# Two attention layers on one core: the shift by the row maxima made from operands of 128 columns

**Profiler page.** How to read it: one execution, slowest core, us unless ns; L and a number is a source line. 1 busy time by engine, 2 the same in 40 slices (tenths; PEclk the granted TensorE clock), 3 DMA queues, 4 the chain that set the end, 5 groups by cost and what they waited for, 6 DMA issues and landing times.

```text
span 3327.4 us, 51129 instructions
## 1 busy us (share of the span) xinstructions
PE 3194.1 (96%) x21580; PEld 2394.8 (72%) x21580; DVE 1659.3 (50%) x1864; ACT 1216.0 (37%) x1373; POOL 1080.8 (32%) x618
## 2 busy tenths in 40 slices
PE   8999999998999999999999999999999999999998
PEld 6875558886787556888678755688767865568876
DVE  4456645435435664443544566444354456644443
ACT  2345542133334553213333455321423255432142
POOL 0036760024004776003300477500430057750042
PEclk9999999999999999999999999999999999999999
DMA  3211013114321101311431110221143111021113
GB/s 121 99 26 33 20 38 111 39 34 125 118 89 33 29 17 38 111 44 31 150 116 64 34 29 17 66 92 39 32 152 108 64 36 33 14 94 61 39 33 111
DMA packets 167937, 211.09 MB, mean 63 GB/s; under 512 B 113569, under 2 KB 126113, under 8 KB 167713
## 3 DMA queue, kind: packets, MB, share of 16 engines
q1 hardware_dynamic: 167712, 207.82, 20.1%
HBM read 132.26 MB, written 50.33 MB: 55 GB/s over the span
## 4 chain that ended last, share of the span: by engine, by line
PE 77%; DVE 8%; issue 5%; SPq 3%; ACT 3%; POOL 3%; DMA 2%; ACTq 0%; POOLq 0%; DVEq 0%
PE score L1060 14%; PE score L1061 13%; PE score L1062 13%; PE lot L1218 9%; PE score L1183 8%; PE lot L1131 5%; PE lot L1134 3%; SPq L395 3%; PE score L1190 2%; DVE recip L851 2%; PE score L1196 2%; PE lot L1166 2%; DVE o_raw L857 2%; POOL acc L515 2%; DMA recip<-recip 1%
## 5 line engine op out<-in xcount | busy, mean ns | idle before, releaser
L515 POOL TENSOR_TENSOR acc<-acc,prob 128x1024 f32<-128x1024 f32 x288 | 705.9, 2451 | 179.6 <-ACT prob L687 153.2
L687 ACT ACTIVATE prob<-score 128x1024 f32<-128x1024 f32 (+3 forms) x576 | 516.7, 910 | 538.0 <-PE score L1196 253.1
L819 DVE TENSOR_REDUCE max_part<-lot 128x1 f32<-128x512 f32 x640 | 409.2, 681 | 182.7 <-PE lot L1134 182.7
L1060 PE MATMUL score<-a_hi,w_hi 128*128 128x512 f32 x1152 | 459.3, 399 | 18.0 <-DVE w_lo L747 6.2
L1218 PE MATMUL lot<-prob,v 128*64 128x512 f32 (+4 forms) x2496 | 468.5, 513 | 0.0
L1061 PE MATMUL score<-a_lo,w_hi 128*128 128x512 f32 x1152 | 450.7, 391 | 0.0
L1062 PE MATMUL score<-a_hi,w_lo 128*128 128x512 f32 x1152 | 449.9, 391 | 0.0
L515 POOL TENSOR_TENSOR acc<-prob 128x1024 f32<-128x1024 f32 x48 | 120.6, 2512 | 860.9 <-ACT prob L687 860.9
L1060 PE MATMUL score<-w_hi,a_hi 128*128 128x256 f32 x1152 | 336.5, 292 | 0.0
L1061 PE MATMUL score<-w_lo,a_hi 128*128 128x256 f32 x1152 | 325.5, 283 | 0.0
L1062 PE MATMUL score<-w_hi,a_lo 128*128 128x256 f32 x1152 | 325.1, 282 | 0.0
(11 more groups left out here) (104 smaller groups left out, 5424.4 us busy)
## 6 DMA issues: line engine op xcount, KB each, us to landing
raw<-weights SPq DMA_DIRECT2D x96, 768.0 KB, 4.5
g_mem<-g SPq DMA_DIRECT2D x24, 1024.0 KB, 4.6
xin<-x_t SPq DMA_DIRECT2D x24, 512.0 KB, 6.4
recip<-recip SPq DMA_DIRECT2D x384, 32.0 KB, 1.8
xr<-x_t SPq DMA_DIRECT2D x24, 512.0 KB, 5.4
x_mem<-xr SPq DMA_DIRECT2D x24, 512.0 KB, 7.3
recip<-recip SPq DMA_DIRECT2D x192, 64.0 KB, 2.0
xr<-x_mem SPq DMA_DIRECT2D x24, 512.0 KB, 7.0
```

Of the source, the lines that this page charges most:

```text
L515: nc.gpsimd.tensor_tensor(acc[:, :, a:b], with_, now, ALU.add).then_inc(added, 1)
L687: nc.scalar.activation(prob[:, ug % P_SLOTS, :, 0:b - a], score[:, u % 2, :, 0:b - a], ACT.Exp, scale=SCALE).then_inc(prob_ok, 1)
L819: nc.vector.reduce_max(max_part[:, t, part, h:h + 1], lot[:, (2 * n + h) % 3, :], AX.X)\
L1060: nc.tensor.matmul(out, w[0], a[0], start=first, stop=False)
```

**Timings so far.**

| | before |
|---|---|
| time, median of 3 runs | 3329.76 us (3327.59 to 3332.67) |
| the profiled execution's own time | 3329.15 us |
| its span in the profile | 3327.4 us |
| TensorE (PE) busy | 3194.1 us, 96% |
| VectorE (DVE) busy | 1659.3 us, 50% |
| ScalarE (ACT) busy | 1216.0 us, 37% |
| GpSimd (POOL) busy | 1080.8 us, 32% |
| granted TensorE clock, mean | 0.996 |

**Reference program.**

```python
def layer_0(x):                                   # x: [4, 1024, 768] as tokens
    n = _gn(x)
    q, k, v = heads(n @ Wq + bq), heads(n @ Wk + bk), heads(n @ Wv + bv)   # 12 heads of 64
    attn = q @ k.T / sqrt(64) + rel_bias_h + rel_bias_w   # biases from q and rel_h, rel_w
    return x + (softmax(attn) @ v) @ Wp + bp

def layer_1(x):
    n = _gn(x)
    q, k, v = split(n @ qkv_w.T)                  # 12 heads of 64
    # every token attends to the 7 x 7 window around it (clipped at the border)
    return x + (softmax(q @ k_window.T / sqrt(64)) @ v_window) @ out_w.T
```

**Modification.** The maxima of a pair are first written out by one instruction to 64 copies of each column (`widen`, ScalarE in layer 0, VectorE in layer 1), rounded to float32r. The matmuls of `shift` then take 128 columns of that tile as weights and a float32r identity, eight for each shift instead of sixteen in float32. In layer 0 the maxima of the next pair end two units sooner; the second part of a pair is normalised at unit 5 instead of 7, and the first part is inverted at unit 11 (12 in the first pair) instead of 10. The bias of a pair is prepared one unit sooner (`bias_first`). There are six buffers of probabilities instead of five. At the end of layer 1 the last sums are inverted before the pair in front is normalised, and at the end of both layers half of the last spread goes out on ScalarE's queue. The biases of pairs 3 to 5 and chunk 9 of the weights are loaded at other points, since their buffers moved.

```diff
 ORDER = (list(range(QT)), [0, 7, 1, 6, 2, 5, 3, 4])
-P_SLOTS = 5
+P_SLOTS = 6
 LAST = PAIRS - 1
-SET_OF = ([0, 3, 2, 0, 1, 2], [0, 1, 2, 0, 1, 2])
-SET_LOADS = [128 + 16, 64, 128, 64]
+SET_OF = ([0, 3, 2, 0, 3, 2], [0, 1, 2, 0, 1, 2])
+SET_LOADS = [128 + 16, 0, 128, 128]
 G_SLOTS = 3
...
-BEFORE = [1, 1, 0] + [1] * 7 + [0, 1, 1, 0, 1, 1]
+BEFORE = [1, 1, 0] + [1] * 9 + [0, 0, 1, 1]
 BEFORE_FIRST = [1] * 13 + [0, 1, 1]
...
          [2 + 9 * (k // 2) for k in range(PAIRS * QT - len(QK_MAX))])
-V_SHIFT = (98, 33)
+V_SHIFT = (110, 33)
+V_WIDE = (16, 24)
 V_GROUPS = VN * CT
...
+def recips_until(f, p, h):
+    return recips_before(f, p, h) + 1 + f % 2
 def columns_of(f, h):
...
     return before + SET_LOADS[0] if f % 2 else before + 64 * SET_OF[0][:p + 1].count(s)
+def max_of_layer_1(f, p):
+    return f // 2 * (2 + PAIRS) * QT + (2 + p + 1) * QT
...
     prob = m.put("prob", [128, P_SLOTS, 2, HALF], at=one)
-    acc = m.put("acc", [128, 2, TOKENS], at=one + 20 * KB)
+    acc = m.put("acc", [128, 2, TOKENS], at=one + 24 * KB)
+    max_wide = m.put("max_wide", [128, 4, 256], F32R, at=one + 40 * KB)
     sums4 = m.put("sums4", [128, 2, CHUNK], at=one + 44 * KB)
...
     rel_raw = m.put("rel_raw", [128, 128], at=three + 20 * KB)
+    ident_raw = m.put("ident_raw", [128, 128], at=three + 21 * KB)
+    v_wide = m.put("v_wide", [128, 4, CHANNELS], F32R, at=three + 12 * KB)
...
-    bias_at = [m.at, one + 28 * KB, one + 36 * KB, slot_at[1]]
+    bias_at = [m.at, one + 36 * KB, one + 32 * KB, slot_at[1]]
     m.at += 8 * KB
...
         b_hi_raw.append(m.put(f"b_hi_raw{s}", [128, TOKENS], at=at))
-        b_lo.append(m.put(f"b_lo{s}", [128, TOKENS], F32R, at=at + 4 * KB))
-        b_lo_raw.append(m.put(f"b_lo_raw{s}", [128, TOKENS], at=at + 4 * KB))
+        b_lo.append(s != 1 and m.put(f"b_lo{s}", [128, TOKENS], F32R, at=at + 4 * KB))
+        b_lo_raw.append(s != 1 and m.put(f"b_lo_raw{s}", [128, TOKENS], at=at + 4 * KB))
     onehot = m.put("onehot", [128, TOKENS], F32R)
-    ident = m.put("ident", [128, 128])
+    ident = m.put("ident", [128, 128], F32R)
     rel_hi = m.put("rel_hi", [128, 128], F32R)
...
         "turned", "b_first", "max_mm", "max_ok", "col_ok", "shift_mm"))
-    half_max_ok = sem("half_max_ok")
+    half_max_ok, wide_ok = sem("half_max_ok"), sem("wide_ok")
     shifted, b_hi_ok, b_lo_ok = sem("shifted"), sem("b_hi_ok"), sem("b_lo_ok")
...
+    def wide_at(p):
+        return max_wide[:, :, :] if p else v_wide[:, :, 2 * CHUNK:]
+    def widened(p):
+        return (wide_at(p).rearrange("p a (b r) -> p a b r", r=64),
+                max_col[:, p, :, :].rearrange("p (a b) h -> p a (b h)", b=2).unsqueeze(3)
+                .to_broadcast([128, 4, 4, 64]))
     def sums_bank(f, p, h):
...
-    N_SETUP = 5
+    def spread_at(f, p, h, n, k):
+        a = 64 * (n // 2) + 32 * k
+        if f % 2 == 0:
+            b = h * HALF + n % 2 * CHUNK
+            return recip[a:a + 32, p, b:b + CHUNK], recip4[32 * n:32 * n + 32, h, :]
+        return (recip[a:a + 32, p, n % 2 * HALF:(n % 2 + 1) * HALF],
+                recip4[32 * n:32 * n + 32, :, :].rearrange("p a b -> p (a b)"))
+    N_SETUP = 6
...
                     sp.wait_ge(v_mm, f * VN + 2 * QT)
-                elif p == 3 or p == 5:
+                elif p > 2:
                     sp.wait_ge(score_ok, unit_no(f, p - 3, 2 * QT - 1))
...
+                sp.wait_ge(recip_ok, recips_until(f, p, h))
                 if f % 2 == 0:
-                    sp.wait_ge(recip_ok, recips_before(f, p, h) + 1)
                     sp.wait_ge(score_ok, unit_no(f, p, 11 + 4 * h))
-                    for n in range(4):
-                        for k in range(2):
-                            a, b = 64 * (n // 2) + 32 * k, h * HALF + n % 2 * CHUNK
-                            sp.dma_start(recip[a:a + 32, p, b:b + CHUNK],
-                                         recip4[32 * n:32 * n + 32, h, :]).then_inc(recip_in, 16)
-                    return
-                sp.wait_ge(recip_ok, recips_before(f, p, 0) + 2)
-                for n in range(4):
+                for n in range(2 if last_part(f, LAST) == part_no(f, p, h) else 4):
                     for k in range(2):
-                        a = 64 * (n // 2) + 32 * k
-                        sp.dma_start(recip[a:a + 32, p, n % 2 * HALF:(n % 2 + 1) * HALF],
-                                     recip4[32 * n:32 * n + 32, :, :].rearrange("p a b -> p (a b)"))\
-                            .then_inc(recip_in, 16)
+                        sp.dma_start(*spread_at(f, p, h, n, k)).then_inc(recip_in, 16)
...
             for dst, src in ((bqk, bqk_in), (rel_raw, rel_in), (onehot_raw, onehot_in),
-                             (ident, ident_in), (bv, bv_in), (bp, bp_in)):
+                             (ident_raw, ident_in), (bv, bv_in), (bp, bp_in)):
                 sp.dma_start(dst[:], src).then_inc(const_in, 16)
...
                         spread(f, p - 1, 1)
-                    if p == 2:
-                        sp.wait_ge(score_ok, unit_no(f, 1, 2 * QT - 1))
+                    if p == LAST:
+                        sp.wait_ge(score_ok, unit_no(f, LAST - 1, 2 * QT - 1))
                         weights(f, 9)
...
                     nc.scalar.activation(b_lo[s][:, :], b_lo_raw[s][:, :], ACT.Copy).then_inc(b_first, 1)
+            def widen(f, p):
+                act.wait_ge(col_ok, f // 2 * PAIRS + p + 1)
+                if p > 1:
+                    act.wait_ge(shift_mm, pair_no(f, p) - 1)
+                nc.scalar.activation(*widened(p), ACT.Copy).then_inc(wide_ok, 1)
...
                         if layer == 0:
-                            if n == VN - 6:
+                            if n == V_WIDE[0]:
+                                widen(f, 0)
+                            if n == VN - 5:
                                 bias_hi(f, 0)
-                            if n == VN - 5:
+                            if n == VN - 4:
                                 bias_turn(f, 1, 0)
-                            if n == VN - 4:
+                            if n == VN - 3:
                                 bias_turn(f, 1, 1)
-                            if n == VN - 3:
+                            if n == VN - 2:
                                 bias_first(f, 1)
...
                                 weight_hi(f, QK_CHUNKS + V_CHUNKS + u // 8)
-                            if u == 8 and p:
+                            if u == 7 and p:
                                 out_hi(f, p - 1, 1)
...
                                 sums_copy(f, p, 0)
-                            if u == 11:
+                            if u == (11 if p else 13) and p < LAST:
+                                widen(f, p + 1)
+                            if u == 12:
                                 out_copy(f, p, 0)
-                            if u == 13:
                                 if ahead:
                                     bias_first(f, p + 2)
-                                if p < LAST:
-                                    bias_hi(f, p + 1)
+                            if u == 13 and p < LAST:
+                                bias_hi(f, p + 1)
                         else:
...
                 sums_copy(f, LAST, last)
+                act.wait_ge(recip_ok, recips_until(f, LAST, last))
+                for n in range(2, 4):
+                    for k in range(2):
+                        act.dma_start(*spread_at(f, LAST, last, n, k)).then_inc(recip_in, 16)
                 if layer == 1:
...
                                         ALU.max).then_inc(col_ok, 1)
+            def widen(f, p):
+                dve.wait_ge(max_ok, max_of_layer_1(f, p))
+                if p == 0:
+                    dve.wait_ge(x_spilled, 16 * CT * (f // 2 + 1))
+                elif p == 1:
+                    dve.wait_ge(v_mm, (f + 1) * VN)
+                else:
+                    dve.wait_ge(shift_mm, pair_no(f, p) - 1)
+                nc.vector.tensor_copy(*widened(p)).then_inc(wide_ok, 1)
...
             nc.vector.tensor_copy(rel_hi[:, :], rel_raw[:, :]).then_inc(const_ok, 1)
+            nc.vector.tensor_copy(ident[:, :], ident_raw[:, :]).then_inc(const_ok, 1)
             dve.wait_ge(const_ok, 4)
...
                         made += 1
+                    if layer == 1 and at == V_WIDE[1]:
+                        widen(f, 0)
                     if at == V_SHIFT[layer]:
                         shift(f, 0)
+                if layer == 1:
+                    widen(f, 1)
                 if layer == 0:
...
                             shift(f, p + 1)
+                        if p + 2 < PAIRS:
+                            widen(f, p + 2)
                         if p >= 2:
...
                             weight_lo(f, QK_CHUNKS + V_CHUNKS + u // 8)
-                        if u == 7 and p:
+                        if u == 5 and p:
                             normalise(f, p - 1, 1)
...
                             out_lo(f, p - 1, 1)
```

(18 more changed lines are left out.)

**Effect.** The edit saved 1.5% of the run time.

The changed kernel takes 3280.36 us (median of 5 runs, 3275.94 to 3281.21) against 3329.76 us, a ratio over the runs of 0.9846 with a 95% interval of 0.9833 to 0.986 (the two medians alone give 0.985). It is faster by 49 us where 98 us were forecast, and it lies outside the range (3200 to 3268 us). Two more parts are read from rows alone: the shorter shift in layer 1, and the end of layer 1. In layer 0 the shorter shift cost more than it brought, because its operands are made by VectorE and ScalarE in places where they come late.

The account below looks back on a forecast made before the run. The prediction took TensorE, busy for 96% of the span, to bound the kernel. Its terms summed as 3330 - 58 - 40 - 8 + 8 = 3232 us, 8 times in 10 between 3200 and 3268 us.

Parts of the forecast that it names:

- TensorE bounds the kernel, so work taken off it counts nearly in full: Where the change acts: TensorE is busy for 96% of the span, so removed work and waits count nearly in full.
- 48 times 1.2 us is 58 us: Shifts of both layers, 24 pairs each: from 1.90 us to 0.7 us of TensorE apiece, 58 us less.
- 35 to 45 us of the 51 us of waiting for maxima come back: TensorE's 40 waits for a maximum's reduction, 51.3 us: 35 to 45 us back through earlier chain and moved normalisation.
- 8 us of new cost: 48 copies writing out the maxima and a later weight chunk load in layer 0's last pair: 8 us allowed.
- About 8 us at the ends of layer 1: Four ends of layer 1, output waiting 20.4 us for the last remainder: inverting first gives about 8 us.

**Why the prediction was right about the direction and wrong about the size.**

The kernel became faster by 49 us, from 3329.76 to 3280.36 us; 98 us were forecast. The main cause of what was gained is a VectorE operation taken out of the way of TensorE. The second normalisation of a pair moved from unit 7 to unit 5, where TensorE is busy with the product with v and waits for no reduction. With this small move alone taken back the kernel took 3309.25 us, so it is worth 29 us. Two more gains stand in the rows: the wait at the end of layer 1 for the last remainder fell from 20.4 to 4.3 us, and sixteen pairs of layer 1 became shorter by 10.2 us together, by the shorter shift and by a wait for exponentials that was gone. Neither was put back alone, so their worth in time is not shown. Losses in layer 0 stand against these: with the old shift put back there, in layer 0 alone, the kernel took 3268.36 us, 12 us less.

Both halves of the forecast were too large. It took 58 us of work from TensorE and, on balance, 40 us of waits. In the traces TensorE's busy time fell by 36 us and its idle time by 15 us.

**"TensorE bounds the kernel, so work taken off it counts nearly in full": right in part in layer 1, wrong in layer 0.** In layer 1 a shift lost 0.8 us. A pair lost 0.64 us on average, and only 0.4 us in the one image where no other wait went away, since new waits for exponentials took part of the gain. In layer 0 the shift itself went from 1.80 to 1.11 us, but in pairs 2 to 5 it waits 0.55 us for ScalarE to write the maxima out, and the product with v behind it waits 0.38 us for an output copy that ScalarE does after that. 0.55 + 1.11 + 0.38 = 2.04 us: nothing is left of the gain.

**"48 times 1.2 us is 58 us": the step that failed most.** One part was the count, since the 16 shifts of pairs 2 to 5 in layer 0 gained nothing. The other part was the price. The sum took 0.7 us for a shift, from half the columns. The starts of its matmuls stayed 0.12 us apart, as with 256 columns before, and the shift takes 1.0 to 1.1 us, so that mostly 0.7 to 0.8 us were saved where 1.2 were taken.

**"35 to 45 us of the 51 us of waiting for maxima come back": half right.** 29 us did: the waits are 22.0 us now. Against them stand 5.3 us of a new wait, for the bias, in the first pair of layer 0. The half that came back is the normalisation's: with the move taken back, 25 us of the wait return. The other half, the chain shift, high part, remainder, maxima, was forecast to end sooner because it starts sooner and has less in it. It starts sooner, but VectorE now needs 6.2 us from the subtraction behind the shift to the reduction, where it needed 5.6 us. TensorE still waits 1.23 us in each of pairs 2 to 4. The remainder of the bias is a VectorE operation with both inputs in SBUF, and it is now due 0.19 us after one of GpSimd's additions has begun; it takes 3.26 us instead of 1.68. With GpSimd's additions cut short in layer 0 (most of the row sums left out) it took 1.23 us, the waits of these pairs went, and the kernel took 3246.54 us, 34 us less. The prediction read durations from rows of before as if they were fixed. They held the wait for GpSimd: 1.68 us for a remainder that takes 1.23 us alone, 2.29 us for a normalisation that takes 0.68 us alone. That wait depends on where in GpSimd's rhythm an operation arrives.

The Trainium skill, "SBUF — State Buffer", section "SBUF: two separate sides", says that a VectorE operation with two SBUF inputs and a GpSimd operation that reads SBUF share a pair of ports which the first to start holds for its whole instruction, while the other one stands. The traces agree: 0.17 us alone and 1.75 us behind an addition for a join of 16 columns.

**"8 us of new cost": too small, and without a row behind it.** The forecast named the later chunk of weights and the copies. The chunk made TensorE wait 2.9 to 3.8 us in each image, 13.5 us in all. With the chunk asked for earlier the kernel took 3272.02 us, 8 us less; not the whole 14 us, since GpSimd's additions then ended last in that pair (8.3 us of waiting). The copies brought 8.7 us of waits for the written-out maxima, and 6.1 of the 10.5 us of waits for the output copy, which fell to 4.4 us with the old shift in layer 0. The forecast counted on these engines having time to spare, but at this place TensorE waits for what they make. A fall of the granted clock was not in the sum either: in three of the four images it fell to 0.50 behind the wait for the chunk, where the kernel before kept 1.00.

**"About 8 us at the ends of layer 1": too small, and without a row that gives the 8 us.** The wait for the last remainder lost 16 us, of which 1.2 us came back in the wait behind it (7.2 to 8.4 us).

The gains of these runs overlap and are not to be added: cutting GpSimd's additions and putting back the old shift in layer 0 remove the same waits of pairs 2 to 4. What the six probability buffers do alone was not tried.

**What to carry to other kernels.**

Before work is taken from the bounding engine, look at who makes its new operands and when: a step that shortens TensorE by 0.7 us and hands it a wait of 0.9 us is a loss. A duration in the trace of a VectorE operation with two SBUF inputs is not a constant while GpSimd runs; compare its shortest with its mean (0.17 and 1.22 us here), and place it by GpSimd's rhythm or give it an input that is not in SBUF (the second was not tried here). Where the engines work strictly in order, look for long operations in front of short ones that someone waits for: to move one such line was worth 29 us, while the shorter matmuls of layer 0 cost 12 us on balance.

**What the runs showed of the hardware.**

A VectorE instruction of 16 columns took 1.75 us when it came 0.69 us into an addition of GpSimd, and ended 0.04 us after it. The subtraction of a PSUM operand from an SBUF one (`b_lo_raw`, 1.22 us) and the reciprocal with one SBUF input (1.74 us) kept their lengths beside the same additions. The other way round, a remainder that went ahead of an addition made that addition take 3.21 us instead of 2.4. Standing counts as busy time: with GpSimd's additions cut short in layer 0 VectorE's busy time fell from 1758.0 to 1650.2 us with the same 1889 instructions.

Float32r matmuls of 128 columns with full weights started 0.12 us apart, no closer than those of 256 columns. The 32 float32 instructions of the old shift, with weights of 64 columns, stood 1.80 / 32 = 0.06 us apart.

After a wait of 2.10 us of TensorE the granted clock was 0.52 for the next 3.5 us in the run with the earlier chunk. It stayed at 1.00 after a wait of 2.07 us in another image of the same run, and after one of 2.12 us at the same place in the kernel before. The level of 0.52 is close to 1.2 of 2.4 GHz; the scores ran in 0.63 us instead of 0.39 us while it lasted. In the stretch around it, from the product with v at unit 13 of the last pair to the output projection, the image whose clock stayed up took 48.1 us, the three others 49.5 to 49.7 us.
